# Quad pairs 5 and 7 in a second pair of PSUM banks, mixing four beats behind the gathers, and a reordered begin

**Profile.** How to read it: one execution, slowest core, us unless ns; L and a number is a source line. 1 busy time by engine, 2 the same in 40 slices (tenths; PEclk the granted TensorE clock), 3 DMA queues, 4 the chain that set the end, 5 groups by cost and what they waited for, 6 DMA issues and landing times.

```text
span 1107.2 us, 30073 instructions
## 1 busy us (share of the span) xinstructions
PE 948.2 (86%) x11582; PEld 833.7 (75%) x11582; DVE 496.8 (45%) x1629; ACT 564.2 (51%) x1174; POOL 434.4 (39%) x473
## 2 busy tenths in 40 slices
PE   2568778889899896999869998799979998689998
PEld 1457667778788786888868888688878887568677
DVE  6111231333464464543646455464454546444355
ACT  4434424446675653656547665466554454454331
POOL 4000010560117563275643756247560566500261
PEclk9577765686999995998979988699966999599999
DMA  6546954453828364383654848456564533311112
GB/s 153 131 91 140 295 113 108 99 145 77 191 54 226 97 158 128 90 225 92 151 135 111 214 102 187 104 117 180 126 135 105 137 101 87 83 40 36 33 47 63
DMA packets 172844, 135.79 MB, mean 123 GB/s; under 512 B 63830, under 2 KB 159350, under 8 KB 172256
## 3 DMA queue, kind: packets, MB, share of 16 engines
q1 hardware_dynamic: 158930, 110.46, 40.5%
q0 software_dynamic: 12288, 22.04, 7.8%
q10 hardware_dynamic: 1486, 1.38, 0.5%
HBM read 85.59 MB, written 48.23 MB: 121 GB/s over the span
## 4 chain that ended last, share of the span: by engine, by line
PE 32%; issue 5%; DMA 5%; DVE 5%; ACT 3%; POOL 3%; DVEq 1%; ACTq 0%; POOLq 0%
PE kg L1294 5%; PE kg L1439 4%; PE e L1328 4%; PE hy L1398 4%; PE hy L1408 4%; DMA got<-yrows,pos 3%; PE back L1454 3%; PE e L1454 3%; PE back L1340 1%; PE hy L1389 1%; PE misc L1361 1%; DVEq L1109 1%; POOL xrows L632 1%; ACT kb L734 1%; ACT tn L749 1%
## 5 line engine op out<-in xcount | busy, mean ns | idle before, releaser
L734 ACT ACTIVATE kb<-kg 112x896 f32<-112x896 f32 x224 | 205.6, 918 | 187.9 <-PE kg L1294 186.8
L1294 PE MATMUL kg<-rT,wk 98*112 98x112 f32 x1792 | 269.8, 315 | 33.4 <-ACT kb L734 26.0
L632 POOL DMA_INDIRECT xrows<-tn,pos x192 | 189.2, 986 | 248.2 <-DVE pos L1089 119.8
L1294 PEld LDWEIGHTS kg<-rT,wk 98*112 98x112 f32 x1792 | 233.9, 207 | 59.8 <-ACT kb L734 40.0
L652 POOL DMA_INDIRECT got<-yrows,pos x192 | 184.7, 962 | 195.4 <-issue 136.3
L1328 PE MATMUL e<-kb,win 112*32 112x64 f32 x6272 | 199.4, 290 | 16.5 <-DMA gate_bias<-in_L_ffn_gate_b_dram 7.9
L785 ACT ACTIVATE hT<-hy,staged 128x128 f32<-128x128 f32 x420 | 131.1, 366 | 138.1 <-PE hy L1398 135.1
L1328 PEld LDWEIGHTS e<-kb,win 112*32 112x32 f32 x6272 | 169.1, 129 | 37.8 <-issue 18.6
L1110 DVE COPY staged<-table 128x642 f32 x210 | 106.9, 509 | 161.1 <-DVE yo L1119 150.9
L1398 PE MATMUL hy<-xT,staged 128*128 128x128 f32 x840 | 147.9, 303 | 1.6 <-issue 1.3
L1408 PE MATMUL hy<-staged,hT 128*128 128x128 f32 x840 | 142.3, 296 | 3.7 <-ACT hT L785 2.3
(11 more groups left out here) (140 smaller groups left out, 868.7 us busy)
## 6 DMA issues: line engine op xcount, KB each, us to landing
win<-xpad SPq DMA_DIRECT2D x56, 784.0 KB
xin<-xrows SPq DMA_DIRECT2D x48, 256.0 KB
yrows<-yo SPq DMA_DIRECT2D x48, 256.0 KB
t_row<-in_x_dram SPq DMA_DIRECT2D x64, 112.0 KB
xpad<-xs SPq DMA_DIRECT2D x240, 28.0 KB
out_dram<-t_row SPq DMA_DIRECT2D x56, 112.0 KB
xs<-in_x_dram SPq DMA_DIRECT2D x48, 112.0 KB
xrows<-tn SPq DMA_DIRECT2D x4, 896.0 KB, 15.7
```

The costliest lines, as they stand in the source:

```text
L632: pool.indirect_dma_start(xrows[n % 2], bass.IndirectOffsetOnAxis(ap=pos[n % 2][:, i:i + 1], axis=0), tn[:, c * C:(c + 1) * C], None) \
L734: act.activation(kb[:, lo:lo + 8 * PATCHES].rearrange("p (h k) -> p h k", h=2), kg[0:WIN, :].rearrange("p (h k) -> p h k", h=2)[:, :, 0:4 ...
L1294: mm = pe.matmul(kg_bank[j % 2][0:WIN, i * PATCHES:(i + 1) * PATCHES], wk[:, at:at + WIN], r[:, :, :, b4 + i], start=True, stop=True, skip ...
```

**Starting point.**

| what | value |
|---|---|
| median of 3 runs (lowest, highest) | 1095.94 us (1092.79, 1105.02) |
| profiled execution: its time, its span | 1109.32 us, 1107.2 us |
| PE busy (matmuls) | 948.2 us, 86% |
| ACT, DVE, POOL busy | 564.2, 496.8, 434.4 us |
| mean granted TensorE clock | 0.863 of full speed |
| PE busy in the first 126 us | 76.87 us, clock 0.77 |
| PE busy from 375 to 500 us | 110.54 us, clock 0.86 |
| PE busy in the last 107 us | 101.90 us, clock 0.99 |

**Computes.**

```python
xn = _ln_c(x)
r = jax.nn.relu((xn @ w_reduce - mean) * (gamma / jnp.sqrt(var + BN_EPS)) + beta)   # 32 channels
kgen = (r @ w_span + b_span).reshape(B, H, W, 16, 49)
out = jnp.einsum('bhwgk,bhwkgc->bhwgc', kgen, patches)   # patches: 7 x 7 neighbourhood of xn
x = x + out.reshape(B, H, W, 128)
t = x.reshape(B, H * W, 128)
xf = _ln_t(t).reshape(-1, 128)
probs = jax.nn.softmax(xf @ gate_w + gate_b)
top2_vals, top2_idx = jax.lax.top_k(probs, 2)
...
h = jax.nn.gelu(xf @ w1 + bb1, approximate=False)        # for each expert, 256 hidden
y = h @ w2 + bb2
acc + we[:, None] * y                                    # we: 0 for experts not chosen
...
t = t + acc
```

**Modification.** Pairs 5 and 7 of a quad's weights (only 7 in the second quad of a chunk, none in the first quad of all) go to the banks of `e` and `back`, once the strips of the quad before have left them. In the begin the odd pairs of the first quad go to two `hy` banks, and DVE copies them to `kb`. Half 1's rows of the normalized image are written later than half 0's; in the begin the loads of `t_row` and of the gate weights move behind some of these writes, and PE waits for the gate weights at the first gate instead of before the first beat. Mixing runs four beats behind the gathers instead of three, the gathers have 20 beats instead of 19, the scatters 23 instead of 25, and DVE computes both parts of the second norm's moments in one beat.

```diff
-    SCATTER = (10, 35)
-    GATHER = (43, 62)
+    SCATTER = (10, 33)
+    GATHER = (43, 63)
...
-    MIX_LAG = 3
+    MIX_LAG = 4
...
-        kg = ctx.enter_context(nc.psum_tensor("kg", [128, 1024], F32))
-        kg_bank = [kg[:, 0:512], kg[:, 512:1024]]
-        e_bank = bank("e")
+        kg_set = [ctx.enter_context(nc.psum_tensor(f"kg{i}", [128, 1024], F32)) for i in range(2)]
+        kg_bank = [kg_set[0][:, 0:512], kg_set[0][:, 512:1024]]
+        e_bank = kg_set[1][:, 0:512]
+        back = kg_set[1][:, 512:1024]
         misc = bank("misc")
-        back = bank("back")
...
+        def set_of(Q, p):
+            return int(Q > 0 and p in ((7,) if Q % QUADS == 1 else (5, 7)))
+
+        def pairs_out(Q, p):
+            k = 8 * Q + p - 1
+            while set_of(k // 8, k % 8) != set_of(Q, p):
+                k -= 1
+                if k < 8:
+                    return 0
+            return k + 1 - 4
...
             put_xn(2, (0,))
+            zero_borders(sp, 1)
             load_window(0, 0, 2)
             load_window(0, 0, 3)
+            put_xn(0, (1,))
+            put_xn(1, (1,))
             load_t(0)
+            put_xn(2, (1,))
             sp.dma_start(gate_sb[:, :], gate_w).then_inc(const_loaded, 16)
             sp.dma_start(gate_bias[:, :], gate_b.partition_broadcast(T)).then_inc(const_loaded, 16)
-            zero_borders(sp, 1)
-            for u in range(3):
-                put_xn(u, (1,))
...
-                    if o == 8 and 2 * n + 3 < UNITS:
-                        put_xn(2 * n + 3)
+                    if o == (8 if n else 23) and 2 * n + 3 < UNITS:
+                        put_xn(2 * n + 3, (0,))
+                    if o == 29 and 2 * n + 3 < UNITS:
+                        put_xn(2 * n + 3, (1,))
...
                     if o == 45 and 2 * n + 4 < UNITS:
-                        put_xn(2 * n + 4)
+                        put_xn(2 * n + 4, (0,))
+                    if o == 57 and 2 * n + 4 < UNITS:
+                        put_xn(2 * n + 4, (1,))
...
-                if o == 2 and 0 <= n - 3 < NC:
+                if o == 3 and 0 <= n - 3 < NC:
                     store_out(n - 3)
-                if o == 3 and 0 < n < NC:
+                if o == 4 and 0 < n < NC:
                     load_t(n)
...
-            for p in range(8):
+            for p in range(0, 8, 2):
                 take_kernels(0, p)
...
+            def take_kernels(p):                       # on DVE, in the begin
+                dve.wait_ge(kg_done, 2 * p + 2)
+                for h in range(2):
+                    lo = ((p // 2) * POS + 8 * (p % 2) + 4 * h) * PATCHES
+                    ins = dve.tensor_copy(kb[:, lo:lo + 4 * PATCHES], hy_bank[h][0:WIN, 0:4 * PATCHES])
+                ins.then_inc(kb_dve, 1)
...
-                    if o in (52, 53):
-                        moments2(2 * n, (o - 52,))
-                    if o in (56, 57):
-                        moments2(2 * n + 1, (o - 56,))
+                    if o in (52, 56):
+                        moments2(2 * n + (o - 52) // 4, (0, 1))
...
-                if j % 2 == 0 and pair:
-                    pe.wait_ge(kb_act, pair)
+                if j % 2 == 0 and Q and pairs_out(Q, j // 2) > 0:
+                    pe.wait_ge(kb_act, pairs_out(Q, j // 2))
+                if j % 2 == 0 and set_of(Q, j // 2):
+                    pe.wait_ge(conv_ready, STRIPS * Q)
+                    pe.wait_ge(t_added, 2 * Q)
+                if j % 2 == 0 and Q == 0 and pair >= 2:
+                    pe.wait_ge(kb_dve if pair % 2 else kb_act, pair // 2)
+                to = hy_bank[j % 2] if Q == 0 and pair % 2 else kg_set[set_of(Q, j // 2)][:, (j % 2) * 512:(j % 2) * 512 + 512]
...
             def gate(n, g):
                 k = 4 * n + g
+                if k == 0:
+                    pe.wait_ge(const_loaded, 16 * 3)
...
             for j in range(16):
                 kernels(0, j)
-            pe.wait_ge(const_loaded, 16 * 3)
```

More of the change, by code:

```diff
@@ L262, in metaformer_kernel @@
         kb_act = sem("kb_act")
+        kb_dve = sem("kb_dve")
         main_done = sem("main_done")
@@ L734, in take_kernels @@
                 act.activation(kb[:, lo:lo + 8 * PATCHES].rearrange("p (h k) -> p h k", h=2),
-                               kg[0:WIN, :].rearrange("p (h k) -> p h k", h=2)[:, :, 0:4 * PATCHES], ACT.Copy) \
+                               kg_set[set_of(Q, p)][0:WIN, :].rearrange("p (h k) -> p h k", h=2)[:, :, 0:4 * PATCHES], ACT.Copy) \
                     .then_inc(kb_act, 1)
@@ L1185, in _ @@
             moments1(3)
+            for p in range(1, 8, 2):
+                take_kernels(p)
             for beat in range(BEATS * (NC + 1)):
@@ L1293, in kernels @@
                     at = g * IMG + 57 - 8 * (b4 + i) - a
-                    mm = pe.matmul(kg_bank[j % 2][0:WIN, i * PATCHES:(i + 1) * PATCHES], wk[:, at:at + WIN],
+                    mm = pe.matmul(to[0:WIN, i * PATCHES:(i + 1) * PATCHES], wk[:, at:at + WIN],
                                    r[:, :, :, b4 + i], start=True, stop=True, skip_group_check=True)
@@ L1302, in apply_wait @@
                 if s == 0:
-                    pe.wait_ge(kb_act, 8 * (Q + 1))
+                    pe.wait_ge(kb_act, 8 * (Q + 1) - 4)
+                    if Q == 0:
+                        pe.wait_ge(kb_dve, 4)
                 k = window_no(n, q // 2, s)
@@ L1436, in dense_first @@
                 else:
-                    pe.wait_ge(kb_act, 8 * QUADS * NC)
+                    pe.wait_ge(kb_act, 8 * QUADS * NC - 4)
                 for f in range(2):
```

**Estimate beforehand.** The prediction took PE, busy 86% of the span, to bound the kernel. It summed 10 + 12 + 16 = 38 us off 1095.94 to 1058 us, with 8 times in 10 between 1038 and 1082.

**Outcome.** Change in run time: -3.2%.

| | before | after |
|---|---|---|
| median (lowest to highest), 4 runs each | 1100.48 us (1092.79 to 1109.02) | 1064.72 us (1061.62 to 1072.09) |
| ratio, 95% interval | | 0.9683 (0.9586 to 0.978) |
| profiled execution, span | 1109.32 us, 1107.2 us | 1072.09 us, 1070.0 us |
| mean granted TensorE clock of it | 0.863 | 0.894 |

The kernel became 3.2% faster. The profiled execution of before lies 9 us above its median, slower than the four timed ones, and that of after 7 us above its own, so differences of the two traces are good to some 10 us at best; sums are therefore checked against the ratios. Averages over several executions leave out those that lie over 1.5% above the fastest of the same kernel and chip.

What follows compares the result with a forecast made beforehand.

Steps and rivals of the forecast that it cites:

- the begin: Start of the kernel: seven waits for copies (7 us) and the gate wait (7 us) go, less 4 us; gain 10 us.
- the banks of pairs 5 and 7: In the quads: pairs 5 to 7 no longer wait for the copy just made; gain 12 us.
- the chunk ends: Turn of tn waits 31.5 us in 5 times; DVE reaches moments and logits earlier; half counted, 16 us.
- The four us: In the begin: taken off because t_row loads issue 14 us later and the second quad's pair 7 waits for their sums.
- the other 19: PE's waits for copies in the quads outside the begin: 26.0 us in all, of which 7 lie in the begin.
- the strongest way to the other side: Late gathers hold DVE, PE stalls at pairs 5 and 7 about 1 us in some 25 quads, chunk ends unchanged: 1100 us.

**Why the time was right and two of its three terms were not.**

The forecast was 1058 us (1038 to 1082), 38 us less, as the sum of 10 us from the begin, 12 us from the banks of pairs 5 and 7, and 16 us from the chunk ends, where mixing runs further behind the gathers. Measured were 1064.72 us, ratio 0.9683 (0.9586 to 0.978). The time lies in the range; two terms were wrong by much and their errors cancelled, which was luck: by the ratios of kernels with one part alone the terms were 11.6 us, 7.5 us lost, and 33 us.

**The main cause is that mixing and the expert traffic were set to other beats** (mixing four beats behind the gathers instead of three, 20 beats for gathers, scatters done two beats earlier, moments in one beat, store and load of `t_row` a beat later). This part alone gave 1070.79 us, ratio 0.9697 (0.9613 to 0.978), 33 us by the ratio and 31 us by the medians; with all of the change but this part the kernel took 1097.94 us, ratio 1.0002 (0.9957 to 1.0048).

**Begin: right in size, within a wide interval.** Ten us were forecast, from seven waits for copies and the wait for the gate weights, less four for a later load of `t_row`, for which pair 7 of the second quad was to wait. The kernel before with the begin alone changed gave 1087.82 us, ratio 0.9895 (0.9799 to 0.9991), 11.6 us. The first strip began at 49.41 us instead of 64.91 with the whole change. The four us went another way than was said: DVE waited 8.52 us for the late load, but pair 7 began without a wait, and what PE lost again in the first quad is in the main 3.27 us before the turning back of the second strip, a wait for which the trace names no cause.

**Banks: the sign was wrong.** The step that failed was "Pairs 5 to 7 no longer wait for the copy just made; I take 12 us of the other 19". The saving itself was sized well: waits for copies are 6.5 us with the change and 18.5 us with the banks alone put back as before, 12.0 us. What the sum left out is the new wait, which the forecast named only as the strongest way to the other side: pair 7 now needs the sums into `t_row`, and in the first quad of a chunk DVE gets to them late, since the program puts them at beats 12 and 14 there and pair 7 at beat 15. The waits are 15.6 us in 8 times, 14.6 of them in the first quads of chunks 3 to 7, one each, and not 1 us in each of 25 quads. The kernel before with the banks alone changed was slower, 1107.87 us, ratio 1.0068 (1.0029 to 1.0107), and the change without them was faster than with them, 1053.88 us, ratio 0.9575 (0.9521 to 0.9629).

**Chunk ends: the step that was priced held; the part gave twice as much.** The forecast was 16 us, because DVE would stand less at mixes whose rows had not landed and so reach moments and logits earlier. That step alone, mixing four beats behind instead of three, gave 1083.62 us, ratio 0.9865 (0.9811 to 0.9919), 15 us; the other pieces of the part had no price of their own, and with them it gave 33 us. DVE's waiting fell from 51.1 us to 31.0 us with that step and to 26.8 us with the whole part. The Trainium skill's page "PSUM — Partial Sum Buffer", section "Engine vs sequencer instructions", calls VectorE's queue strict first in, first out; the trace agrees: in before, at the end of chunk 4, DVE stood 3.13 us for a gathered row at 551.35 us and 0.97, 0.44 and 0.67 us for the next ones, and PE stood 3.21 us, until 559.55 us, for an expert's result that DVE, behind them, had still to take out of its bank:

```profile
551.35 0.35 DVE L1131 SCALAR_TENSOR_TENSOR t_row<-got,wt,t_row 112x128 f32<-112x128 f32 x1 [3.13 <-DMA got<-yrows,pos]
...
559.55 0.69 PE L1389 MATMUL hy<-ident,xin 128*128 128x128 f32 x2 [3.21 <-DVE yo L1119]
```

The forecast set four beats, 8.4 us, against 8.25 us of a gather's landing, and halved what PE waited in front of the turn of `tn`. But that wait was the wrong one to price by: it is 31.5 us before and 34.1 us after. PE's idle time there seems to be whatever of the chain is left when the work in front of it is done, and it stays while the whole stretch gets shorter: first to last turn of `tn` in chunks 3 to 7 take 128.4 us before, 113.1 us with the part alone. That stretch is no measure of the whole kernel either: it was 113.1 us too with mixing four beats behind and a 20th beat for the gathers alone, and that kernel took 1087.25 us.

**What the sum had no term for is the granted clock.** Between its two levels, 2.4 and 1.2 GHz, a pair's matmuls take 1.02 or 1.72 us, so an us at the low level that is full of matmuls loses 1 - 1.02 / 1.72 = 0.41 us. Over the timed executions the clock was low for 247 us on average before (16 of them) and 208 us with this part alone (4), by (1 - clock) x 2 x span; 39 x 0.41 = 16 us, an estimate, and on the high side, since PE idles in part of that time. The Trainium skill's page "TensorE: Matmul & The Clock Gate", section "HAM oscillation — how this bites in real kernels", prices such time at half of itself; the rows here give 0.41. Executions of one kernel differ in this too (by 31 us, one standard deviation, before), so the split between clock and waits is not sharp.

**Left open.** Mixing four beats behind, by itself, gave a ratio of 0.9865, the whole part 0.9697. With the moments in one beat as well it was 0.9881, with the gathers' 20th beat 0.9866: neither adds anything beyond the intervals. So the other 1.7%, known to about 1% either way, lie with the scatters that end earlier, the store and load of `t_row` a beat later, or several pieces together. PE's waits for the expert's rows, 7.2 us before and 4.8 and 5.9 us in the runs that keep the old scatters, are 0.4 us only with the earlier ones, which is small against 1.7% (19 us). Nor are they DVE's waits for gathered rows: with the moments in one beat these were 25.0 us, as low as with the whole part. The granted clock may hold much of them: it was low for 245, 225 and 240 us on average with four beats alone, with the moments and with the 20th beat, and for 208 us with the whole part. But the run with 225 us was no faster than the others, and what would raise the clock is not shown. The remainder was not isolated.

The later writing of half 1's rows in the steady state has no share that can be seen: the begin alone and the other beats for mixing and experts alone multiply to 0.9595, and the change without the banks, which has these rows later as well, measured 0.9575 (0.9521 to 0.9629).

**What to carry to other kernels.**

When a buffer is lent to a second user, price the wait for the first user's last reader, in the stage where that reader is latest, and not only the wait that falls away: here 12.0 us were saved and 15.6 us of new waits paid. Compare the distance in beats between an asynchronous load and the in-order engine that uses it with the time that the load takes to land (8.25 us in the row that was used, 8.02 to 9.87 us in three others of the same chain and 3.65 us in a fifth, against 6.3 us for three beats); one more beat, 8.4 us, gave 1.35%, and a longer distance was not tried, though 25.0 us of waits for gathered rows are left. And where a wait ends a chain, that wait is not the measure of a change to the chain: it may stay while the stretch gets shorter, and the stretch may get shorter while the kernel does not.

**What the runs showed of the hardware that was not expected.**

Part of the gain came as busy time. PE did the same 11582 matmuls in 948.2 us before, 925.5 us with the change and 924.4 us with only mixing and expert traffic set to other beats, at mean granted clocks of 0.863, 0.894 and 0.909. These traces show more of it than the average execution has: the clock was low for 303 us in the profiled execution of before, against 247 us on average over its timed ones. Around one chunk end the same 413 matmuls took 33.75 us at 0.77 and, with that part alone, 30.29 us at 0.87. One fall of the clock can be seen behind PE's longest wait of a chunk end: with the whole change, after 8.38 us of idle in front of the turn of `tn`, the next pair takes 1.72 us, as in the second row below, against 1.03 us of the first, before the wait (timeline of after, PE).

```profile
522.03 1.03 PE L1328 MATMUL kg<-rT,wk 98*112 98x112 f32 x8
...
540.26 1.72 PE L1328 MATMUL kg<-rT,wk 98*112 98x112 f32 x8
```
